# Holding a weight step of GpSimd until X is normed, and one shift of maxima ahead of the turning of X, in a two-layer decoder

### What is the reference?

```python
x = _layernorm(x + _L0_attn_ref(x, ...))                # squares, causal
x = _layernorm(x + _L0_xattn_ref(x, ctx_1024, ...))     # softmax, causal, 16 heads of 8
x = _layernorm(x + _L0_ffn_ref(x, ...))                 # ternary weights, convolution
...
def _layernorm(x, axis=-1, eps=1e-05):
    m = jnp.mean(x, axis=axis, keepdims=True)
    v = jnp.var(x, axis=axis, keepdims=True)
    return (x - m) / jnp.sqrt(v + eps)
...
def weight_quant(w):
    scale = 1.0 / jnp.clip(jnp.mean(jnp.abs(w)), 1e-05)
    return jnp.clip(jnp.round(w * scale), -1, 1) / scale
```

### Which lines change?

GpSimd's `ternary(0)` waits for both tiles' `x1` signals (NT = 2) before its first pass. On TensorE the shift of the last group of tile 0 in the context attention (L, t, g) = (1, 0, 3) is taken out of `ahead`, and is issued one step earlier, right before the turning of tile 1's X instead of right behind it. VectorE's order is not changed.

```diff
                 if g + 1 < NG:
                     maxima(L, t, g + 1)
-                if g < NG:
+                if g < NG and (L, t, g) != (1, 0, NG - 1):
                     shift_rows(L, t, g)
...
-            attention(1, 0, to_second(1)[1:] + lead(1, 1) + to_ffn(0)[:1], AT_10)
+            def shift_and_turn():
+
+                shift_rows(1, 0, NG - 1)
+                x_transpose(1, "x1", 0)
+
+            attention(1, 0, [lambda: out_project(0, 1), shift_and_turn] + to_second(1)[3:] + lead(1, 1) + to_ffn(0)[:1], AT_10)
...
             def ternary(n):
 
                 pool.wait_ge(sig["wcl"], 1)
+                if n == 0:
+                    pool.wait_ge(sig["x1"], NT)
                 t = TERN[:, n, :]
```

### What does the profiler show before the change?

The page is one execution under the profiler, slowest core; times in us unless marked ns, Lnnn a source line. Parts: engine busy times, 40 slices in busy tenths (PEclk is TensorE's granted clock), DMA queues, the critical chain, the costliest instruction groups (busy, mean ns, idle before and its releaser), DMA issues.

```text
span 185.4 us, 4373 instructions; the slowest of 8 cores (184.7 to 185.4 us)
## 1 busy us (share of the span) xinstructions
PE 164.4 (89%) x1629; PEld 104.4 (56%) x1629; DVE 138.7 (75%) x356; ACT 103.3 (56%) x235; POOL 92.8 (50%) x131
## 2 busy tenths in 40 slices
PE   6997969688999979999998778999999999999990
PEld 4476656454764657756877533444554566753580
DVE  7777574729779976897567886589899799859804
ACT  3167785342591473774733568889677663036720
POOL 8945744799523711000002527977877698038302
PEclk9999999999999999999999999999999999999997
DMA  4999999300000000000000000000000000000000
GB/s 84 223 223 269 339 352 340 132 5 0 4 4 0 0 0 5 0 0 4 0 4 4 0 0 0 5 0 0 0 5 0 0 0 4 0 0 2 4 0 28
DMA packets 2182, 9.45 MB, mean 51 GB/s; under 512 B 241, under 2 KB 1010, under 8 KB 1906
## 3 DMA queue, kind: packets, MB, share of 16 engines
q1 hardware_dynamic: 2018, 9.05, 16.9%
q10 hardware_dynamic: 144, 0.13, 0.4%
HBM read 9.05 MB, written 0.13 MB: 50 GB/s over the span
## 4 chain that ended last, share of the span: by engine, by line
PE 65%; DVE 20%; ACT 8%; issue 3%; POOL 2%; POOLq 0%; ACTq 0%; DVEq 0%
PE PS L980 8%; PE PS L563 4%; DVE NMW L2263 3%; PE PS L523 3%; PE PS L970 3%; PE PS L478 3%; PE PS L995 2%; PE PS L971 2%; DVE NMP L1854 2%; PE PS L572 2%; PE PS L1104 2%; PE PS L494 2%; PE PS L467 2%; PE PS L952 2%; PE PS L527 2%
## 5 line engine op out<-in xcount | busy, mean ns | idle before, releaser
L2263 DVE TENSOR_REDUCE NMW<-PS 128x1 f16<-128x512 f32 x32 | 20.7, 687 | 6.4 <-PE PS L952 5.8
L1233 ACT ACTIVATE AREA<-PS,LN_LIFT 128x512 f32<-128x512 f32 (+1 forms) x24 | 14.6, 634 | 18.1 <-PE PS L527 10.9
L1734 POOL TENSOR_TENSOR VP<-VP,AREA 128x512 f32<-128x512 f32 x16 | 20.4, 1277 | 6.7 <-ACT AREA L1462 6.1
L1462 ACT ACTIVATE AREA<-PS,LN_LIFT 128x512 f32<-128x512 f32 x32 | 20.3, 686 | 4.2 <-PE PS L971 3.9
L1854 DVE TENSOR_REDUCE NMP<-PS 128x4 f16<-128x512 f32 (+2 forms) x24 | 14.4, 626 | 4.7 <-PE PS L495 4.6
L1590 POOL TENSOR_TENSOR SM<-SM,powm 128x1 f32<-128x1 f32 (+1 forms) x11 | 6.6, 601 | 20.9 <-DVE SM L1795 20.8
L1589 POOL TENSOR_TENSOR SM<-SM,powm 128x1 f32<-128x1 f32 x2 | 1.1, 549 | 30.4 <-DVE SM L1795 30.4
L980 PE MATMUL PS<-AREA,VX 128*64 128x256 f32 x128 | 15.5, 385 | 0.0
L1730 POOL TENSOR_TENSOR VP<-AREA 128x512 f32<-128x512 f32 x8 | 10.1, 1266 | 6.7 <-ACT AREA L1462 6.6
L563 PE MATMUL PS<-AREA,VP 128*32 128x128 f32 (+1 forms) x288 | 12.4, 269 | 0.8 <-POOL AREA L1597 0.8
L970 PE MATMUL PS<-AREA,KHL 128*128 128x512 f16 x32 | 12.2, 383 | 0.9 <-ACT AREA L1455 0.9
(11 more groups left out here) (382 smaller groups left out, 436.3 us busy)
## 6 DMA issues: line engine op xcount, KB each, us to landing
W<-in_w SPq DMA_DIRECT2D x1, 3460.0 KB, 28.0
W<-in_w SPq DMA_DIRECT2D x1, 1888.0 KB, 18.5
AREA<-in_convrows SPq DMA_DIRECT2D x1, 768.0 KB, 12.8
AREA<-in_w SPq DMA_DIRECT2D x1, 512.0 KB, 7.6
R<-in_rows SPq DMA_DIRECT2D x1, 512.0 KB, 9.8
W<-in_w SPq DMA_DIRECT2D x1, 416.0 KB, 13.1
W<-in_w SPq DMA_DIRECT2D x1, 283.0 KB, 28.5
W<-in_w SPq DMA_DIRECT2D x1, 259.0 KB, 6.3
```

The costliest lines, as they stand in the source:

```text
L1233: f(PN[:, n % RING, 0:HG * nq], bank(4 + n % 2, 0, HG * nq), func, scale=scale, bias=bias).then_inc(*did("p"))
L1462: f(PX[:, c % 2, kt, :], bank(3 + (NK * c + kt) % 2), ACT.Exp, scale=float(XD) ** -0.5, bias=LN_LIFT[:]).then_inc(*did("px"))
L1734: g_.tensor_tensor(XS[:, c % 2], XS[:, c % 2], PX[:, c % 2, kt], ALU.add).then_inc(*did("xadd" if kt == NK - 1 else None))
L2263: v.tensor_reduce(NMW[:, c, m:m + 1], bank(1 + n % 2 if n else 3), AX.X, ALU.max, negate=True).then_inc(*did("xmax"))
```

### What were the times without the change?

| what | before |
|---|---|
| time, median of 3 runs | 187.2 us |
| the profiled execution: its time | 187.18 us |
| the profiled execution: its span | 185.4 us |
| PE (TensorE matmul) busy | 164.4 us, 89% |
| DVE (VectorE) busy | 138.7 us, 75% |
| ACT (ScalarE) busy | 103.3 us, 56% |
| POOL (GpSimd) busy | 92.8 us, 50% |
| chain that ended last, by engine | PE 65%, DVE 20%, ACT 8%, issue 3%, POOL 2% |
| spans of the 8 cores | 184.7 to 185.4 us |

### Faster or slower?

About level: a run takes 0.24% less time than it did.

The change takes 0.4 us off: 186.81 us (median of 22 runs, 186.56 the lowest) against 187.23 us for the kernel before in the same series. The ratio is 0.9976, with a 95% interval of 0.9965 to 0.9987. That is faster, and within 0.5%.

What follows compares the result with a forecast made beforehand. The prediction took a chain of dependences through VectorE's norm, not any engine's work, to bound the kernel at this seam. The norm's 0.38 us and up to 0.05 for the reordering, off 187.2, gave 186.8 us, range 186.3 to 187.4.

Steps and rivals of the forecast that it cites:

- slowed by 0.38 us through the overlap: Norm of tile 1's X on VectorE: 0.72 us against a median of 0.345, difference 0.38 us, all on the path.
- the two engines disturbing each other: GpSimd's first ternary pass and VectorE's norm disturb each other over SBUF; holding the pass removes the overlap, worth 0.38 us.
- The reordering: On TensorE, the transpose of the maxima moves into idle time before the turning of X: an estimated 0.05 us.
- this possibility: The copy of the turned X may hide even the reordering's 0.05 us.
- the sum: Norm's 0.38 us plus up to 0.05 for the reordering: 0.38 to 0.43 us off 187.2.
- its later power: GpSimd's power for tile 0's next norm, behind the last ternary pass, ends at about 49.6 instead of 49.16.
- VectorE's wait for that power: VectorE arrives at 49.4 instead of 49.78 and waits some 0.2 us on a side step, expected to be covered.
- The slower outcome that the prediction feared: Held passes meet other VectorE work; the late quantised tile holds up TensorE's queue over a microsecond net: 188.2 us.
- all that follows: The chain of waits runs through the norm of tile 1's X, so its saving should move everything behind it.

### Why was the prediction right?

The cause of the gain, outright: GpSimd's first ternary pass, started 0.05 us before VectorE's norm of the second tile's X, blocked the norm until the pass ended, so that it took 0.72 us in place of 0.34. TensorE, which turns (transposes) this X next, stood idle until the norm was through. Held back behind the norm, the pass no longer blocks it. With the hold alone the kernel took 186.74 us (ratio 0.998) and with the new order on TensorE alone 187.14 us (1.0002), against 187.15 in their series; with both it took 186.81 us (0.9976) against 187.23. That the forecast of 186.8 us was met to 0.01 is closer than these runs can tell, as the two medians of the kernel before show.

- **The norm was read as slowed by 0.38 us through the overlap, all of it on the path.** Right: 0.72 us became 0.34 us, and the turning started 0.37 us earlier on an undisturbed core (one with a clock of 0.999 or better).
- **How the overlap costs time was left as "the two engines disturbing each other".** The runs made it exact. The same norm took 0.34 us with no pass beside it, 0.40 us beside the first of four passes of 0.38 us, 0.72 beside one of 0.70, and 1.15 beside one of 1.13. In each of the three overlaps the norm ended 0.07 to 0.08 us behind the end of the pass. It is held until then, not run at a lower rate. This is what the Trainium skill says on its page "SBUF — State Buffer", section "Who interferes with whom": VectorE's second pair of ports is GpSimd's only one, and where an instruction of VectorE runs in a mode that uses both pairs, as a tensor_scalar can, whichever engine issues first keeps the shared pair for its whole instruction while the other blocks. The trace agrees for passes that GpSimd began first: 0.72 us beside a pass of 0.70, 1.15 beside one of 1.13. No row shown here has VectorE first.
- **The reordering was given 0.05 us.** This term was mis-sized: it measured nothing. With the order alone both the turning (35.68) and the query projection (36.38, and 36.37 before) started where they had started before. The projection waited for ScalarE's copy of the turned X (the last 0.20 us before, 0.26 us with the new order), so a transpose taken out of that stretch freed only time that TensorE waited in. With the hold in place the projection began 0.05 us sooner behind the norm for the new order, but the scores after it began 1.42 us behind the norm's start with either order. The prediction named this possibility and still let the term stand in the range of the sum.
- **GpSimd's pass was forecast to start 0.45 us later, and its later power with it.** It was 0.59 us (from 34.85 to 35.44, and for the end of the power from 48.55 to 49.14). The forecast took the pass to start with the norm's end; it started 0.19 us behind it (35.25 to 35.44).
- **VectorE's wait for that power was forecast at 0.2 us, and covered.** It was 0.17 us, but that size came out by luck, as two misses offset each other. The power was 0.59 us late and not 0.45, and VectorE was forecast to come to it 0.4 us earlier but came 0.07 us earlier (49.00 in place of 49.07). An overlap that the sum did not count had held it up: a 0.28 us subtraction of VectorE, the first step of tile 0's quantisation, ran into GpSimd's last ternary pass and took 0.57. The slower outcome that the prediction feared, in which this side step ends so late that it holds up TensorE, had named such overlaps. It needed over a microsecond; there were a few tenths, and they were covered, as forecast: tile 0's quantised Y was ready at 50.66 us in both kernels, but the slack before TensorE takes it is down from 0.58 to 0.22 us.
- **The gain was forecast to move all that follows.** It did: the last reciprocal of the context attention started 0.36 us earlier, and the span of an undisturbed core went from 184.8 to 184.4 us.

### What carries over to other kernels?

Where one instruction of a group takes twice the group's median, look at what the other engine runs beside it, and from when: here a tensor_scalar of VectorE from SBUF to SBUF that began just behind a pass of GpSimd lasted as long as that pass, so the price was set by the length of the pass and not by the work of the instruction. If the GpSimd work has slack, hold it by a semaphore until the critical instruction is through. Cutting the pass into four gave 0.31 of the 0.37 us by the trace, without a wait, though the timed runs (186.83 against 187.15 us) do not quite separate it from no gain. It saves GpSimd nothing: the four parts took 1.43 us in place of 0.70, and GpSimd's second pass, which started at 35.63 before, started at 36.37 with the cut and at 36.22 with the hold. Then follow the held work to the next place that waits for it, since the delay there adds to the gain on the other side: with GpSimd 0.59 us late and TensorE 0.36 us early, 0.22 us of slack were left of 0.58.

### What did the runs show of the hardware that was not expected?

Not everything VectorE ran beside GpSimd's passes was held. The additions that read one of their two operands from PSUM (QT, 128x128) took 0.21 to 0.22 us with and without a pass beside them: in the kernel before, one ran from 36.17 to 36.39, inside GpSimd's second pass of 35.63 to 37.59.

A held norm does not begin anew when the pass ends. Alone it takes 0.34 us, yet it ended 0.07 to 0.08 us behind the pass, so some 0.26 us of what it takes alone went by while it was held. So a pass of 0.38 us that started 0.06 us ahead of it cost it only 0.06 us.

The pass over 128x1024 took 1.13 us and that over 128x512 took 0.70, while one over 128x128 took 0.38. From 512 to 1024 columns the time grows by 0.43 us, and from 128 to 512 by 0.32.
